# A four-layer model on one core: the shared expert's products in two parts with routing weights carried by the rows, and the first attention's maxima transposed by PE

## The chip, the cores and the metric

The kernel runs on one core of a Trainium2 chip. The metric is the device time of one execution in microseconds (us). Engines: PE (TensorE, matrix products), DVE (VectorE), ACT (ScalarE), POOL (GpSimd), SP (SyncE, which here only issues transfers). PE's clock has two levels, 1.2 and 2.4 GHz; the profile gives it as a share of the full one, so 0.50 or 1.00 in a stretch that lies at one of them.

## What is computed

Sixteen sequences of 56 tokens of width 256 go through two layers; each layer is a cross attention to 1500 context rows of width 128 and a feed-forward part, each behind a layer norm and with a residual. The change touches the first attention and the first feed-forward part, a mixture of 16 experts, of which each token takes two, with at most 128 tokens to an expert, beside a shared expert for all tokens. In the reference, cut to what matters here:

```python
s = jnp.einsum('bhqd,bhkd->bhqk', q, k) * SCALE          # 16 heads of 16
p = jax.nn.softmax(s, axis=-1)
ctx = jnp.einsum('bhqk,bhkd->bhqd', p, v)
...
scores = jnp.sqrt(jax.nn.softplus(xt @ gate_w.T))
_, idx = jax.lax.top_k(scores + gate_b, K)               # K = 2 of E = 16
w = jnp.take_along_axis(scores, idx, axis=1)
w = w / jnp.sum(w, axis=1, keepdims=True)
...                                                      # e, posc, valid: expert, place in it, pos < 128
buf = jnp.zeros((E, CAP, D)).at[e, posc].add(x_pairs)
h = jax.nn.silu(einsum('ecd,eid->eci', buf, W1)) * einsum('ecd,eid->eci', buf, W3)
out = jnp.einsum('eci,edi->ecd', h, W2)
y = (out[e, posc] * (w.reshape(-1) * valid)[:, None]).reshape(T, K, D).sum(axis=1)
shared = (jax.nn.silu(xt @ Ws1.T) * (xt @ Ws3.T)) @ Ws2.T
return y + shared
```

## The kernel before

The whole model is one program of phases, one behind the other, with a barrier between them. Each engine has its own written order of instructions, and the engines meet at semaphores only (`wait_ge` on one, `then_inc` on the other).

**First attention** (`phase_attention0`). One step of the loop handles one batch p: its 1484 keys in 12 tiles s (the last of 76), and, in the same step, the maxima of the scores of batch p + 1, which that batch's softmax needs first. The maxima come from products of the high parts alone (`maxima`, `pre`, three banks of PSUM, 24 units of 112 rows, which are two heads by 56 queries); DVE reduces each unit to a column (`maximum`, `mpart`) and the three chunks to `mcol`, 112 rows by 8 pairs of heads. At the end of a step (s = 10) the maxima must come from rows into columns, spread over the places of the queries: DVE writes `dm`, eight diagonal matrices with minus the maxima on them (one operation of 896 columns), and PE multiplies each with a selecting matrix of 112 rows, `sel` (`max_rows`, line 1651, eight products into `pre`); DVE adds the result to the queries (`QM`, line 1843), and only then can the scores of batch p + 1 start. Behind `max_rows` PE makes the denominators of batch p - 1 (line 1695), the last value products, and the next step's scores and maxima. At s = 2 DVE copies the output sums of batch p - 1 from PSUM (`osum`, line 1821); the denominators, the first value products of batch p and POOL's division wait for that copy. ACT makes the exponentials (line 1747) and the high parts of the keys (line 1735).

**Expert layer** (`phase_moe`). PE makes the router's logits and the first part (128 of the 176 hidden columns) of the shared expert's two input products; DVE works out the routing in about 50 small dependent operations; then comes the shared expert's second part (48 columns, `shared_part(1)`), gated by DVE through tanh from ACT. POOL scatters the token rows, each with the number of its token pair behind its 256 values, to the expert buffers in DRAM in 16 indirect transfers (line 2118), after the index vector `su` (line 2338). SP loads an expert's 128 rows at a time (lines 2093 and 2099). Between the shared expert's second part and the first expert PE makes the shared output: for each of 8 token tiles a product of 128 rows (line 2168) and one of 48 rows (line 2169) into one of two banks; DVE adds each to the residual `x` (line 2356), and PE waits for all eight. One product of 32-bit floats appears as two instructions.

In the loop over the experts PE transposes the rows (line 2181), makes gate and up products (line 2189), transposes the gated values (lines 2198, 2199) and makes the output products (lines 2205 and 2206); ACT copies the result, halved, to `ye` (line 2255), and POOL scatters it back by the pair numbers in `slot_pair` (line 2125). When all is stored, SP gathers the two rows of each token in four transfers (line 2105, two for each half of the tokens), and DVE adds them to `x` with their routing weights `w` in 16 operations (line 2390), each waiting for the one before.

The lines that the change touches are 1649 to 1654, 1742 to 1747, 1817 to 1836, 2096 to 2169, 2255, 2341 and 2354 to 2390.

Of the kernel before, what the change touches and what calls it, by code (L numbers as in the profile page):

```python
# [27 lines left out]
P = 128  # L28
# [1491 lines left out]
def first_keys(nc, g, ctx):  # L1520
# [5 lines left out]
    g.sel32, g.den1 = sb("sel32", [2 * NQ, 4, P]), sb("den1", [P, P])  # L1526
# [27 lines left out]
def phase_attention0(nc, g):  # L1554
# [16 lines left out]
    with ExitStack() as ctx:  # L1571
# [7 lines left out]
        sel32, den1, sel = g.sel32, g.den1, sb("sel", [QP, 4, P], F32R)  # L1579
        mpart, mcol, dm = sb("mpart", [QP, 3, 8]), sb("mcol", [QP, 8]), sb("dm", [QP, 8, QP], F32R)  # L1580
# [6 lines left out]
        pre_psum, pre_max, m_ready, dm_ready, mrow, qm_ready = [  # L1587
            N(n) for n in ("pre_psum", "pre_max", "m_ready", "dm_ready", "mrow", "qm_ready")]
# [37 lines left out]
        def _(pe):  # L1626
# [20 lines left out]
            def max_rows(b):  # L1647
                pe.wait_ge(dm_ready, b + 1)
                for half in range(2):
                    for r in range(4):  # L1650
                        mm = pe.matmul(pre[:, half, r * QP:(r + 1) * QP], sel[:, r, :], dm[:, 4 * half + r, :],
                                       start=(r == 0), stop=(r == 3), skip_group_check=True)
                    mm.then_inc(mrow, 1)
# [75 lines left out]
        def _(act):  # L1729
# [7 lines left out]
            def step(p, i, pair):  # L1737
                for s in range(NK):
                    if s == 0 and held(p + 1):
                        high(p + 1, 1 - i, 0)  # L1740
                        high(p + 1, 1 - i, 1)
                    if held(p):
# [59 lines left out]
        def _(dve):  # L1802
# [12 lines left out]
            def step(p, i, pair):  # L1815
                for s in range(0, NK, 2):
                    if s == PV and held(p - 1):
                        dve.wait_ge(p_used, NK * p)
                        if later(p - 1):
                            dve.wait_ge(o_ready, p - 1)  # L1820
                        dve.tensor_copy(osum[:, :], ob[:, 0:4 * NQ]).then_inc(o_copied, 1)
# [3 lines left out]
                    if s == NK - 2 and held(p + 1):  # L1825
# [4 lines left out]
                        dve.wait_ge(m_ready, b + 1)  # L1830
                        if later(b):
                            dve.wait_ge(mrow, 2 * b)
                        dve.scalar_tensor_tensor(out=dm[:, :, :], in0=mcol[:, :].unsqueeze(2).broadcast_to([QP, 8, QP]),
                                                 scalar=-1.0,
                                                 in1=g.ident[0:QP, 0:QP].unsqueeze(1).broadcast_to([QP, 8, QP]),
                                                 op0=ALU.mult, op1=ALU.mult).then_inc(dm_ready, 1)
# [184 lines left out]
def phase_moe(nc, g):  # L2021
# [7 lines left out]
    with ExitStack() as ctx:  # L2029
# [8 lines left out]
        su, slot_pair = sb("su", [TT, 2 * NT], U32), sb("slot_pair", [P, E], U32)  # L2038
        rows = sb("rows", [TT, 2, NT, D + 1])
# [3 lines left out]
        xe = [sb(f"xe{i}", [P, D + 1]) for i in range(2)]  # L2043
# [10 lines left out]
        rows_ready, scattered, pair_ready = N("rows_ready"), N("scattered"), N("pair_ready")  # L2054
# [11 lines left out]
        SPLIT = [(0, E // 2), (E // 2, E)]  # L2066
        from_ = lambda e, least: not isinstance(e, int) or e >= least
# [12 lines left out]
        def _(sp):  # L2080
# [13 lines left out]
            with sp.Fori(0, E // 2 - 1) as u:  # L2094
                for i in range(2):
                    e = 2 * u + i
                    sp.wait_ge(xT_psum, e + 1)
                    sp.wait_ge(pair_ready, e + 1)
# [9 lines left out]
        def _(pool):  # L2108
# [6 lines left out]
            pool.wait_ge(steps, 28)  # L2115
            for t in range(NT):
# [5 lines left out]
            for e in range(E):  # L2122
                pool.wait_ge(pair_ready, e + 1)
# [8 lines left out]
        def _(pe):  # L2132
# [30 lines left out]
            shared_part(1)  # L2163
            pe.wait_ge(sh_steps, 8)
            for t in range(NT):
                if t >= 2:
                    pe.wait_ge(sh_added, t - 1)
                pe.matmul(ps[5 + t % 2][0:TT, 0:D], hs[0][:, t * TT:(t + 1) * TT], w2a[:, E, :], start=True, stop=False)
                pe.matmul(ps[5 + t % 2][0:TT, 0:D], hs[1][0:FB, t * TT:(t + 1) * TT], w2b[:, E, :],
                          start=False, stop=True).then_inc(sh_out, 1)  # L2170
            pe.wait_ge(sh_added, NT)
# [47 lines left out]
        def _(act):  # L2219
# [16 lines left out]
            def step(n, pair, i):  # L2236
# [13 lines left out]
                if at_stage(n, 3):  # L2250
                    e = n - 3
                    act.wait_ge(y_psum, e + 1)
                    if from_(n, 5):
                        act.wait_ge(y_stored[1 - i], 16 * (pair - 2 + i))
                    act.activation(ye[1 - i][:, :], bY[1 - i][:, 0:D], ACT.Copy, scale=0.5).then_inc(y_ready, 1)
# [9 lines left out]
        def _(dve):  # L2265
# [75 lines left out]
            dve.tensor_tensor(a3(w), a3(w), den[:, :].unsqueeze(1).broadcast_to([TT, 2, NT]), ALU.mult).then_inc(side, 1)  # L2341
# [12 lines left out]
            for t in range(NT):  # L2354
                dve.wait_ge(sh_out, t + 1)
                dve.scalar_tensor_tensor(out=g.x[:, t, :], in0=ps[5 + t % 2][0:TT, 0:D], scalar=0.5, in1=g.x[:, t, :],
                                         op0=ALU.mult, op1=ALU.add).then_inc(sh_added, 1)

            def step(n, pair, i):
                if at_stage(n, 0):  # L2360
                    dve.wait_ge(x_in[i], 16 * pair + 16)
                    dve.tensor_copy(slot_pair[:, n:n + 1] if isinstance(n, int) else slot_pair[:, bass.ds(n, 1)],
                                    xe[i][:, D:D + 1]).then_inc(pair_ready, 1)
                    dve.wait_ge(xT_psum, n + 1)
# [20 lines left out]
            for t in range(NT):  # L2385
                for k in range(2):
                    dve.wait_ge(gathered[t // 4], 32)
                    if t or k:
                        dve.wait_ge(summed, 2 * t + k)
                    dve.scalar_tensor_tensor(out=g.x[:, t, :], in0=yg[:, k, t, :], scalar=w[:, k, t:t + 1],  # L2390
                                             in1=g.x[:, t, :], op0=ALU.mult, op1=ALU.add).then_inc(summed, 1)
# [251 lines left out]
def build(nc, a, out):  # L2643
    with ExitStack() as ctx:
# [17 lines left out]
        g.xbuf = nc.dram_tensor("xbuf", [E * CAP + 2 * T, D + 1], F32).ap()  # L2662
# [127 lines left out]
```

## Time and profile before

| | |
|---|---|
| median of three runs | 2241.15 us (2239.74 to 2242.74) |
| profiled execution | 2241.21 us |
| its span, first to last instruction | 2239.4 us |
| PE, DVE, ACT, POOL busy, share of the span | 90%, 77%, 55%, 56% |
| mean granted clock of PE | 0.946 |
| first attention | about 847 to 1231 us |
| expert layer | about 1268 to 1389 us |

The shares are means over stages with different limits, so they say little on a change that touches two of them. More is to be had from the stretches: how long each engine was busy in one, which clock PE was granted, what ended each engine's idle time (the timeline writes it in brackets: us idle, and what released the engine), and when a transfer landed. "<-" stands between what an instruction writes and what it reads; x8 is a count of merged instructions.

### The profile page before, as it was taken

What the parts mean: (1) busy time and instruction counts of PE and PEld (TensorE: products, weight loads), DVE (VectorE), ACT (ScalarE), POOL (GpSimd) and SP (SyncE); (2) the same over time, 40 slices, a digit from 0 to 9 for tenths busy, and PEclk for the clock granted to TensorE, in tenths of its full rate; (3) what the DMA queues carried; (4) which work ended last, traced back from release to release, by engine and by line L of the source; (5) the groups of instructions that cost most, each with busy time, mean ns of one, the idle gap of its engine ahead of it and who ended that gap; (6) DMA issues with size and microseconds to landing.
All of it is one profiled execution on the core that took longest, in us unless ns stands there. A gap on an engine that the chain in (4) does not pass through costs nothing. (4 is left out here: it accounts for less than half of the span.)

```text
span 2239.4 us, 48991 instructions
## 1 busy us (share of the span) xinstructions
PE 2004.3 (90%) x17910; PEld 1649.8 (74%) x17910; DVE 1730.4 (77%) x2549; ACT 1229.3 (55%) x2124; POOL 1258.4 (56%) x1031
## 2 busy tenths in 40 slices
PE   6999999999999767999988785878999999999775
PEld 3788788878887555777777543657999999999763
DVE  5788888788888666888886434859899999999577
ACT  2788888888888513565655212664444444444443
POOL 0666666666666404545452041544898989898450
PEclk9999999999999866999999777989999999999988
DMA  2524222332332322434341343584222323231230
GB/s 87 175 99 167 113 113 112 153 128 98 130 135 115 129 73 90 176 126 168 133 153 58 116 135 90 158 209 143 102 102 103 109 94 116 81 118 38 90 128 17
DMA packets 117615, 262.18 MB, mean 117 GB/s; under 512 B 48033, under 2 KB 87106, under 8 KB 108338
## 3 DMA queue, kind: packets, MB, share of 16 engines
q1 hardware_dynamic: 113634, 248.88, 31.7%
q10 hardware_dynamic: 2304, 7.34, 0.8%
q0 software_dynamic: 1536, 3.94, 0.5%
q8 instruction: 105, 1.72, 0.3%
q14 instruction: 36, 0.29, 0.0%
HBM read 154.89 MB, written 109.20 MB: 118 GB/s over the span
## 5 line engine op out<-in xcount | busy, mean ns | idle before, releaser
L384 DVE TENSOR_REDUCE rk<-n_sq 128x1024 f32 (+2 forms) x384 | 465.8, 1213 | 124.1 <-ACT n_sq L332 121.6
L332 ACT ACTIVATE n_sq<-n_slot 128x1024 f32<-128x1024 f32 (+1 forms) x384 | 394.4, 1027 | 135.5 <-PE n_slot L292 126.3
L290 PE MATMUL n_slot<-n_wh,n_yh 128*128 128x512 f32 (+1 forms) x768 | 318.6, 415 | 2.0 <-PEq L485 2.0
L292 PE MATMUL n_slot<-n_wh,n_yl 128*128 128x512 f32 (+1 forms) x768 | 303.4, 395 | 0.0
L291 PE MATMUL n_slot<-n_wl,n_yh 128*128 128x512 f32 (+1 forms) x768 | 302.0, 393 | 0.0
L1441 POOL TENSOR_TENSOR p_S<-p_S,a_mb 128x896 f32<-128x896 f32 x94 | 255.3, 2754 | 68.0 <-ACT a_mb L1486 68.0
L1813 DVE TENSOR_REDUCE a_mpart<-a_pre 112x1 f32<-112x512 f32 (+1 forms) x384 | 238.7, 668 | 46.5 <-PE a_pre L1644 43.5
L1441 POOL TENSOR_TENSOR a_S<-a_S,a_mb 128x896 f32<-128x896 f32 (+1 forms) x89 | 240.7, 2741 | 39.5 <-ACT a_mb L1486 39.5
L1747 ACT ACTIVATE a_pr<-a_sc 128x896 f32<-128x896 f32 x192 | 171.8, 917 | 150.7 <-PE a_sc L1673 150.7
L264 POOL TENSOR_TENSOR n_khat<-n_kb,n_rs 128x240 f32<-128x240 f32 x192 | 114.7, 597 | 234.7 <-DVE n_rs L399 234.6
L1499 ACT ACTIVATE p_S<-p_S 128x896 f32<-128x896 f32 x96 | 91.5, 953 | 161.3 <-POOL p_S L1441 158.0
L1499 ACT ACTIVATE a_S<-a_S 128x896 f32<-128x896 f32 x96 | 91.0, 952 | 153.1 <-POOL a_S L1441 146.6
L292 PEld LDWEIGHTS n_slot<-n_wh,n_yl 128*128 128x128 f32 (+1 forms) x768 | 142.7, 186 | 35.4
L1250 PE MATMUL a_ring<-a_Qh,a_yh 128*128 128x448 f32 (+1 forms) x384 | 155.6, 405 | 12.4 <-DVE a_y L1352 5.6
L1262 PEld LDWEIGHTS a_ob<-a_y,p_S 128*128 128x128 f32 (+1 forms) x1344 | 163.9, 193 | 2.7
L1262 PE MATMUL a_ob<-a_y,p_S 128*128 128x129 f32 (+1 forms) x1344 | 165.1, 276 | 0.0
L1262 PEld LDWEIGHTS a_ob<-a_y,a_S 128*128 128x128 f32 (+1 forms) x1344 | 161.6, 191 | 4.3 <-issue 1.9
L1262 PE MATMUL a_ob<-a_y,a_S 128*128 128x129 f32 (+1 forms) x1344 | 163.0, 275 | 1.7 <-issue 1.7
L290 PEld LDWEIGHTS n_slot<-n_wh,n_yh 128*128 128x128 f32 (+1 forms) x768 | 143.0, 186 | 29.2 <-issue 2.3
L291 PEld LDWEIGHTS n_slot<-n_wl,n_yh 128*128 128x128 f32 (+1 forms) x768 | 143.8, 187 | 26.7
L251 POOL TENSOR_TENSOR n_kb<-n_kb,n_kbias 128x256 f32<-128x256 f32 x192 | 141.6, 737 | 5.8 <-ACT n_kb L346 5.8
L1251 PE MATMUL a_ring<-a_Ql,a_yh 128*128 128x448 f32 (+1 forms) x384 | 141.4, 368 | 0.0
(395 smaller groups left out, 4729.9 us busy)
## 6 DMA issues: line engine op xcount, KB each, us to landing
vdram<-n_v SPq DMA_DIRECT2D x16, 1632.0 KB, 5.3
a_v<-vdram SPq DMA_DIRECT2D x16, 1632.0 KB, 6.7
kTdram<-n_kT SPq DMA_DIRECT2D x16, 1484.0 KB, 5.0
a_kT<-kTdram SPq DMA_DIRECT2D x16, 1484.0 KB, 7.5
n_yT<-in_ctxT SPq DMA_DIRECT2D x16, 750.0 KB, 9.1
yhdram<-n_yh SPq DMA_DIRECT2D x16, 750.0 KB, 6.4
yldram<-n_yl SPq DMA_DIRECT2D x16, 750.0 KB, 8.5
a_yh<-yhdram SPq DMA_DIRECT2D x16, 750.0 KB, 4.2
```

The source lines that it names most:

```text
L251: pool.tensor_tensor(kb[0:n, k % KB, :], kb[0:n, k % KB, :], kbias[0:n, :], ALU.add)\
L290: pe.matmul(dst, high, wh[:, cols], start=True, stop=False)
L291: pe.matmul(dst, high, wl[:, cols], start=False, stop=False)
L292: mm = pe.matmul(dst, low, wh[:, cols], start=False, stop=True)
L332: act.activation(sq[0:n, w, :], slot[w][0:n, :], ACT.Square).then_inc(slot_free, 1)
L384: dve.tensor_reduce(g.rk[0:n, b, j, 8 * s:8 * s + 8], sq[0:n, (2 * j + s) % 3, :].rearrange("p (h d) -> p h d", h=8), X, ALU.add)\
L1250: pe.matmul(dst, high, Qh[i][:, cols], start=True, stop=False)
L1262: mm = pe.matmul(ob[k][:, (q - lo) * (C + 1):(q - lo + 1) * (C + 1)], S[k_][0:n, j, q * P:(q + 1) * P], y1[k_][0:n, j, :], start=(j == 0 a ...
L1441: pool.tensor_tensor(S[1 - i][0:n, j, :], S[1 - i][0:n, j, :], (mb2 if last else mb)[0:n, :], ALU.subtract)\
L1499: act.activation(S[1 - i][0:n, j, :], S[1 - i][0:n, j, :], ACT.Exp).then_inc(p_ready, 1)
L1747: act.activation(pr[0:n, s % 4, :, :], sc[s % 2][0:n, :, 0:HALF], ACT.Exp).then_inc(p_ready, 1)
L1813: dve.tensor_reduce(mpart[:, chunk, k:k + 1], pre[0:QP, unit % 3, 0:hi - lo], X, ALU.max).then_inc(pre_max, 1)
```

## The change

In the first attention the diagonal matrices go. PE transposes `mcol` to 8 rows by 112 columns in a free place of `pre`, DVE copies that to `mT`, and the eight spreading products read `mT` with selecting matrices of eight rows, which carry the minus sign. The copy of the output sums moves from DVE to ACT, ahead of the exponential of tile 2.

In the expert layer the shared output gets four whole banks, two token tiles in each. All eight products of 128 rows come before those of 48 rows; DVE adds two tiles at a time. A row carries a second extra value, half its routing weight, already divided by the sum; ACT multiplies an expert's result with it instead of with 0.5, and the last sums become four plain additions of four tiles each. POOL's scatter waits for the weights also, and the waits on `pair_ready` count two copies per expert.

```diff
             def max_rows(b):
-                pe.wait_ge(dm_ready, b + 1)
+                pe.wait_ge(m_ready, b + 1)
+                pe.transpose(turned, mcol[:, :], g.ident[0:QP, 0:QP]).then_inc(mT_psum, 1)
+                pe.wait_ge(mT_ready, b + 1)
                 for half in range(2):
                     for r in range(4):
-                        mm = pe.matmul(pre[:, half, r * QP:(r + 1) * QP], sel[:, r, :], dm[:, 4 * half + r, :],
+                        mm = pe.matmul(pre[:, half, r * QP:(r + 1) * QP], sel[:, 4 * half + r, :], mT[:, :],
                                        start=(r == 0), stop=(r == 3), skip_group_check=True)
                     mm.then_inc(mrow, 1)
...
+                    if s == PV and held(p - 1):
+                        act.wait_ge(p_used, NK * p)
+                        if later(p - 1):
+                            act.wait_ge(o_ready, p - 1)
+                        act.activation(osum[:, :], ob[:, 0:4 * NQ], ACT.Copy).then_inc(o_copied, 1)
...
-                    if s == PV and held(p - 1):
-                        dve.wait_ge(p_used, NK * p)
-                        if later(p - 1):
-                            dve.wait_ge(o_ready, p - 1)
-                        dve.tensor_copy(osum[:, :], ob[:, 0:4 * NQ]).then_inc(o_copied, 1)
...
-                        dve.wait_ge(m_ready, b + 1)
+                        dve.wait_ge(mT_psum, b + 1)
                         if later(b):
                             dve.wait_ge(mrow, 2 * b)
-                        dve.scalar_tensor_tensor(out=dm[:, :, :], in0=mcol[:, :].unsqueeze(2).broadcast_to([QP, 8, QP]),
-                                                 scalar=-1.0,
-                                                 in1=g.ident[0:QP, 0:QP].unsqueeze(1).broadcast_to([QP, 8, QP]),
-                                                 op0=ALU.mult, op1=ALU.mult).then_inc(dm_ready, 1)
+                        dve.tensor_copy(mT[:, :], turned).then_inc(mT_ready, 1)
...
-        rows = sb("rows", [TT, 2, NT, D + 1])
+        su, slot_pair, slot_w = sb("su", [TT, 2 * NT], U32), sb("slot_pair", [P, E], U32), sb("slot_w", [P, E])
+        rows = sb("rows", [TT, 2, NT, D + 2])
...
+        SHARED = (0, 5, 6, 7)
...
-                    sp.wait_ge(pair_ready, e + 1)
+                    sp.wait_ge(pair_ready, 2 * e + 2)
...
             pool.wait_ge(steps, 28)
+            pool.wait_ge(w_ready, 1)
...
             pe.wait_ge(sh_steps, 4)
             shared_part(1)
+            pe.wait_ge(steps, 22)
+            shared_out = lambda t: ps[SHARED[t // 2]][0:TT, t % 2 * D:(t % 2 + 1) * D]
+            for t in range(NT):
+                pe.matmul(shared_out(t), hs[0][:, t * TT:(t + 1) * TT], w2a[:, E, :], start=(t % 2 == 0), stop=False,
+                          skip_group_check=True)
             pe.wait_ge(sh_steps, 8)
             for t in range(NT):
-                if t >= 2:
-                    pe.wait_ge(sh_added, t - 1)
-                pe.matmul(ps[5 + t % 2][0:TT, 0:D], hs[0][:, t * TT:(t + 1) * TT], w2a[:, E, :], start=True, stop=False)
-                pe.matmul(ps[5 + t % 2][0:TT, 0:D], hs[1][0:FB, t * TT:(t + 1) * TT], w2b[:, E, :],
-                          start=False, stop=True).then_inc(sh_out, 1)
-            pe.wait_ge(sh_added, NT)
+                mm = pe.matmul(shared_out(t), hs[1][0:FB, t * TT:(t + 1) * TT], w2b[:, E, :], start=False, stop=True,
+                               skip_group_check=True)
+                if t % 2 == 1:
+                    mm.then_inc(sh_out, 1)
+            pe.wait_ge(sh_added, NT // 2)
...
+                    act.wait_ge(pair_ready, 2 * e + 2)
                     if from_(n, 5):
                         act.wait_ge(y_stored[1 - i], 16 * (pair - 2 + i))
-                    act.activation(ye[1 - i][:, :], bY[1 - i][:, 0:D], ACT.Copy, scale=0.5).then_inc(y_ready, 1)
+                    act.activation(ye[1 - i][:, :], bY[1 - i][:, 0:D], ACT.Copy,
+                                   scale=slot_w[:, e:e + 1] if isinstance(e, int) else slot_w[:, bass.ds(e, 1)]).then_inc(y_ready, 1)
...
-            dve.tensor_tensor(a3(w), a3(w), den[:, :].unsqueeze(1).broadcast_to([TT, 2, NT]), ALU.mult).then_inc(side, 1)
+            dve.scalar_tensor_tensor(out=rows[:, :, :, D + 1], in0=a3(w), scalar=0.5,
+                                     in1=den[:, :].unsqueeze(1).broadcast_to([TT, 2, NT]), op0=ALU.mult,
+                                     op1=ALU.mult).then_inc(w_ready, 1)
...
+            for m in range(NT // 2):
+                dve.wait_ge(sh_out, m + 1)
+                xs = g.x[:, 2 * m:2 * m + 2, :]
+                dve.scalar_tensor_tensor(out=xs, in0=ps[SHARED[m]][0:TT, :].rearrange("p (a n) -> p a n", a=2), scalar=0.5,
+                                         in1=xs, op0=ALU.mult, op1=ALU.add).then_inc(sh_added, 1)
...
+                    dve.tensor_copy(slot_w[:, n:n + 1] if isinstance(n, int) else slot_w[:, bass.ds(n, 1)],
+                                    xe[i][:, D + 1:D + 2]).then_inc(pair_ready, 1)
...
+            for n in range(2):
+                tiles = slice(4 * n, 4 * n + 4)
+                dve.wait_ge(gathered[n], 32)
                 for k in range(2):
-                    dve.wait_ge(gathered[t // 4], 32)
-                    if t or k:
-                        dve.wait_ge(summed, 2 * t + k)
-                    dve.scalar_tensor_tensor(out=g.x[:, t, :], in0=yg[:, k, t, :], scalar=w[:, k, t:t + 1],
-                                             in1=g.x[:, t, :], op0=ALU.mult, op1=ALU.add).then_inc(summed, 1)
+                    if k:
+                        dve.wait_ge(summed, 2 * n + 1)
+                    dve.tensor_tensor(g.x[:, tiles, :], g.x[:, tiles, :], yg[:, k, tiles, :], ALU.add).then_inc(summed, 1)
...
-    sel = (row[None, None, :] == HD0 * (2 * np.arange(4)[None, :, None] + col // NQ) + HD0 - 1).astype(np.float32)
+    pair = np.arange(8)
+    sel = -((pair[:, None, None] == pair[None, :, None]) & (row[None, None, :] == 2 * HD0 * (pair[None, :, None] % 4) + HD0 - 1))\
+        .astype(np.float32)
```

## Rows read from the trace of the kernel before

**Rows 1.** Busy time by stretch: us, busy (instructions) of each engine, PEclk, DMA.

```profile
986.00:1009.00 23.00, 21.68 (x622) 17.72 (x626) 20.39 (x34) 14.83 (x18) 12.41 (x9) 1.00 0.41 147
...
1296.00:1300.00 4.00, 3.61 (x10) 0.98 (x8) 0.00 (x0) 0.35 (x1) 3.09 (x4) 1.00 0.98 347
...
1305.00:1310.00 5.00, 5.00 (x10) 2.19 (x10) 1.27 (x3) 0.00 (x0) 4.07 (x5) 0.50 0.31 92
...
1331.00:1345.00 14.00, 14.00 (x61) 8.37 (x60) 5.92 (x21) 5.17 (x20) 4.87 (x5) 1.00 0.30 94
```

**Rows 2.** Timeline, DVE, attention: start us, us, instruction, [us idle <-releaser].

```profile
980.63 1.09 DVE L1833 SCALAR_TENSOR_TENSOR a_dm<-a_mcol,ident 112x896 fp32r<-112x896 f32 x1
...
1002.00 0.18 DVE L1828 TENSOR_REDUCE a_mcol<-a_mpart 112x8 f32<-112x24 f32 x1
1002.30 1.09 DVE L1833 SCALAR_TENSOR_TENSOR a_dm<-a_mcol,ident 112x896 fp32r<-112x896 f32 x1
1004.14 1.16 DVE L1843 TENSOR_TENSOR a_QM<-a_pre,a_QH 128x448 fp32r<-128x448 f32 x2 [0.74 <-PE a_pre L1651]
...
1009.56 0.38 DVE L1821 COPY a_osum<-a_ob 128x224 f32<-128x224 f32 x1
1010.40 1.95 DVE L1813 TENSOR_REDUCE a_mpart<-a_pre 112x1 f32<-112x512 f32 x3 [0.46 <-PE a_pre L1644]
```

**Rows 3.** Timeline, PE, same stretch of the attention.

```profile
1002.87 0.27 PE L1673 MATMUL a_sc<-a_QM,a_kl 64*76 64x224 f32 x2
1003.45 1.10 PE L1651 MATMUL a_pre<-a_dm,a_sel 112*128 112x112 f32 x8 [0.31 <-DVE a_dm L1833]
```

**Rows 4.** Timeline, PE, from the shared expert's second part to the first expert.

```profile
1291.04 8.57 PE L2146 MATMUL m_ps<-l_xnT,m_w 128*48 128x448 f32 x16 [5.88 <-DVE a_y L2353]
1302.71 1.20 PE L2168 MATMUL m_ps<-m_w2a,a_y 128*112 128x256 f32 x2 [3.10 <-DVE a_y L2353]
...
1319.56 1.19 PE L2169 MATMUL m_ps<-m_w2b,a_y 48*112 48x256 f32 x2
1321.27 1.11 PE L2181 MATMUL m_ps<-ident,m_xe 128*128 128x128 f32 x4 [0.52 <-DVE x L2356]
```

**Rows 5.** DVE's timeline; line 2093: ns min/median/max, first to last start us.

```profile
1288.01 0.17 DVE L2338 CAST m_su<-m_sidx 112x16 uint32<-112x16 f32 x1
...
1288.43 0.17 DVE L2341 TENSOR_TENSOR m_w<-m_w,m_den 112x16 f32<-112x16 f32 x1
...
L2093 SPq DMA_DIRECT2D m_xe<-xbuf x2: 328/380/432, 1310.7 to 1311.1; - x2
...
DMA to landing us min/median/max: 1.9/2.2/2.4
```

**Rows 6.** Line 2105; the last sums in DVE's timeline; line 1888.

```profile
L2105 SPq DMA_DIRECT2D m_rows<-ypairs x4: 348/484/490, 1374.4 to 1375.9; - x4
...
DMA to landing us min/median/max: 3.8/6.2/7.9
...
1379.94 9.31 DVE L2390 SCALAR_TENSOR_TENSOR x<-m_rows,m_w,x 112x256 f32<-112x256 f32 x16 [13.25 <-DMA m_rows<-ypairs]
...
L1888 DVE TENSOR_TENSOR x<-x,a_bo x1: 2285/2285/2285, 1233.0 to 1233.0; 112x2048 f32<-112x2048 f32 x1
```

**Rows 7.** Timeline, PE, in the loop over the experts.

```profile
1340.34 0.60 PE L2205 MATMUL m_ps<-m_w2a,m_heT 128*128 x2
1340.86 0.70 PE L2206 MATMUL m_ps<-m_w2b,m_heT 48*128 x2
1341.49 0.44 PE L2181 MATMUL m_ps<-ident,m_xe 128*128 128x128 f32 x2
```

**Rows 8.** Single lines: ns min/median/max, first and last start us, forms.

```profile
L965 PE MATMUL q_tp<-ident,l_xn x128: 257/259/288, 1407.2 to 1482.1; 112*128 112x112 f32 x128
...
L2282 DVE COPY m_lg<-m_ps x1: 291/291/291, 1274.4 to 1274.4; 112x128 f32<-112x128 f32 x1
```

**Rows 9.** Timeline, ACT, attention.

```profile
1010.25 1.74 ACT L1747 ACTIVATE a_pr<-a_sc 128x896 f32<-128x896 f32 x2 [0.70 <-PE a_sc L1673]
```

## What the change does to the time: a prediction

> **What bounds the kernel now.** I read the page first, then the busy time by stretch, then each engine's timeline in the two stages that the diff touches, and last the times to landing of the transfers between them. The change has two halves that share nothing: the first attention, a loop over 16 batches in which PE and DVE hand work to each other, and the expert layer, in which three engines and the DMA take turns.
>
> In the attention both engines look full: in 23 us PE is busy for 21.68 and DVE for 20.39 [rows 1]. Which of them sets the pace is read from the short waits. DVE stands idle 0.74 us before its sums of QM and 0.46 after its copy of the output sums, both times for PE [rows 2]. PE stands idle 0.31 us before the products that spread the maxima, for DVE's a_dm [rows 3]. So at this seam the path runs: last maximum, a_mcol, a_dm on DVE; then spreading products, denominators, next scores and first maxima on PE; and back to DVE. All that PE does between the last scores and the next maxima is on the path; of DVE's work, only what lies ahead of the spreading products.
>
> In the expert layer PE ends the shared expert's second input part at 1291.04 + 8.57 = 1299.61, sits idle 3.10 us until DVE has gated it, runs 32 output instructions until 1320.75, and starts the first expert at 1321.27, released by DVE's last sum [rows 4]. The tokens were there long before: their loads are issued at 1310.7 and 1311.1 and land 1.9 to 2.4 us later, so at 1312.6 and 1313.5 [rows 5]. The shared expert is late by 8 us. Behind the experts DVE waits for the gathered rows and then makes 16 dependent sums, 9.31 us in all [rows 6].
>
> **Shared expert by parts.** Eight output products (16 instructions) of the first part now follow 1299.61 at once, into four banks, where PE idles today; the other eight need DVE's gating, which ends before 1302.71 as now. Today one instruction costs (1319.56 - 1302.71) / 30 = 0.56 us at a granted clock of 0.50, the lower level, 1.2 GHz [rows 1, 4]; PE had idled just before. Afterwards nothing is idle between the input part, which ended at the upper level (1.00 in 1296 to 1300 [rows 1]), and the products. At that level two instructions of this width take 0.52 us with 128 rows and 0.63 with 48 [rows 7]: 8 x 0.52 + 8 x 0.63 = 9.2 us, so PE ends at 1308.8 and DVE's last of four sums of 512 columns (about 0.7 us; 2048 took 2.285 [rows 6]) at 1309.6. That is hidden under the tokens' way, which is late next.
>
> That way grows: POOL's scatter waits for the weight column too, which is written two operations after the index vector, at 1288.60 instead of 1288.18 [rows 5], so by 0.42 us. Queued behind this wait on POOL are the 16 scatters, behind them SP's token loads and the experts: all move by 0.42. A row grows by four bytes in 1028; I cost that at nothing. The first load lands at 1313.05, the first expert starts about 1313.15 and is **8.1 us earlier**. For its clock I assume no change. The copy of slot_w (some 0.17 us, as other DVE operations of few columns [rows 5]) and ACT's new wait lie in a loop in which PE is busy for 14.00 of 14 us [rows 1], so they cost nothing; without PE as cover it would be 16 x 0.17 = 2.7 us.
>
> **The last sums.** The rows come weighted from ACT and are added by four sums of 1024 columns: 2.285 / 2 + 0.08 = 1.22 us each [rows 6]. Two need the first two transfers (here today at 1379.9, when DVE starts); two need the last, which lands at 1375.9 + 7.9 = 1383.8. The first two are done by 1382.4, so the transfer is late next: 1383.85 + 2 x 1.24 = 1386.35 against 1379.94 + 9.31 = 1389.25, **2.9 us**. The expert layer gains 11.0 together; 8 to 13 with a landing or the clock of the experts' start somewhat off.
>
> **Maxima transposed by PE.** Removed from the path: a_dm, 1.09 us. Added: PE's transpose, a DVE copy of 112 columns and two hand-overs. But the transpose can't start when a_mcol is ready, at 1002.18: it stands behind PE's scores, whose last pair starts at 1002.87 [rows 2, 3]. That pair's 224 columns stream for 0.1 us at 2.4 GHz; a change in the number of rows costs about 0.63 - 0.52 = 0.11 [rows 7]; so the transpose begins at 1003.08. One of 112 columns takes 0.26 [rows 8]; a hand-over from PE to DVE I take at 0.05; 128 columns out of PSUM took DVE 0.291 [rows 8], 112 then 0.27; and PE follows DVE in 0.06 (a_dm ended at 1003.39, the products began at 1003.45 [rows 2, 3]). 1003.08 + 0.26 + 0.05 + 0.27 + 0.06 = 1003.72 against 1003.45: **0.27 later**. The trace of before has neither this transpose nor products of so few rows. Low bound: no price for rows and a copy of 0.17 as for 16 columns [rows 5], 1003.51. High: twice the price for rows, the dearest transpose (0.288 [rows 8]) and the copy of 224 columns (0.38 [rows 2]), 1003.96.
>
> Behind it the eight-row products leave the array arranged otherwise than the denominators want it. The way back from 48 to 128 rows lies within the same 0.63 and in the two transposes after it [rows 7]; I take 0.15, between nothing and 0.25. That is 0.42 us a step, bounds 0.06 and 0.76, in 15 steps; in the first, where PE has no scores, the transpose starts at once and some 0.3 is won. **15 x 0.42 - 0.3 = 6.0 us lost**, bounds 0.6 and 11.1.
>
> The Trainium skill, TensorE: Matmul & The Clock Gate, section LDWEIGHTS (loading the stationary operand), says that a weight load takes time by its columns and that its rows don't matter. By it the rows would have no price of their own on the way back, and the loss would be 15 x 0.27 - 0.3 = 3.8. In this trace the 48-row pair took 0.11 us more than the 128-row pair of the same width, so I keep the row.
>
> **Sums copied by ScalarE.** DVE's 0.38 us leave a place behind which DVE idles 0.46 for PE: nothing is won [rows 2]. On ACT the copy (0.4 as on DVE) stands before the exponential that starts at 1010.25 after 0.70 us idle [rows 9]: hidden. Queued behind it are that exponential and PE's products on it; without the gap it would cost 16 x 0.4 = 6.4. The cast of sel, twice as wide, runs once, before the first maxima: at most its 0.6 us, which I leave out.
>
> **The sum.** The profiled execution took 2241.21 us (span 2239.4 and 1.8 around it), the median of the three 2241.15; what holds for one holds for the other. 2241.2 - 8.1 - 2.9 + 6.0 = **2236.2 us**.
>
> **Rivals.**
> A. Rows have no price and the hand-overs are short: 0.15 us a step, 2.0 in all, 2241.2 - 11.0 + 2.0 = 2232.2. For it: weights of one product can load under another. Against: rows 7. The skill's rule on weight loads, above, leads this way. Chance 0.25.
> B. Each of the eight few-row products waits for its weights: (0.63 - 0.52) / 2 = 0.055 each, 0.44 a step, 6.6 in all, 2236.2 + 6.6 = 2242.8: slower than before. It is so as soon as a step loses over (11.0 + 0.3) / 15 = 0.75. For it: PE runs them back to back today, 1.10 us for eight [rows 3], with no slack to hide a load. Against: the 0.11 in rows 7 may be paid once per change, not per product. Chance 0.12.
> C. The lower clock comes under the shared products all the same: 32 x 0.56 from 1299.6 is 1317.5, with the last sum 1318.3, so 3.0 won instead of 8.1, 2241.3. For it: PE was busy for 5.00 of 5 us there and was granted 0.50 [rows 1]. Against: no idle time comes ahead of them. Chance 0.10.
> D. DVE bounds the attention after all: 1.09 + 0.38 - 0.27 = 1.20 a step, 18 in 15 steps, 2241.2 - 18 - 11 = 2212. For it: 20.39 of 23 us busy. Against: its waits for PE. Chance 0.05.
>
> **How the numbers follow.** The forecast has 0.45, with 2 us to either side; 0.03 stay for what I don't see. The runs of before spread over 3.0 us, so about 0.2%, 4.5 us, is what can be told from no change: faster means under 2236.7. Over half of the forecast, A and D lie there, with some of the rest 0.57. The other part of the forecast, C and most of B lie within: 0.40. Slower 0.03. The range goes from A's lower part to B: 2230.5 to 2242.8; D and the worst of B are left out.
>
> **What would show it.** Right: steps of about 22.1 us where an undisturbed one takes 21.67 now (a_dm at 980.63 to a_dm at 1002.30 [rows 2]); PE idle for DVE's copy instead of a_dm; shared products without a gap ahead of them; a first expert released by a DMA, 8 us nearer to the first scatter; last sums that end 2.5 us behind the last landing. Wrong: steps of 21.7 or less (A, D), of 22.5 and more (B), a granted clock of 0.50 under the shared products (C).

## The result, and the profile after

The changed kernel took 2246.8 us (median; 2240.6 to 2248.1) beside 2240.4 (2235.0 to 2245.5) for the kernel before: ratio 1.0024, 95% interval [1.0013, 1.0034]. It is slower here, where 2236.2 was forecast; measured once more (below) it took 2242.3, which can't be told from before. That it isn't faster holds in both. Its profiled execution took 2243.45 us, one of its quicker ones: the trace shows 2.2 us of the loss, and some 4 us more of the medians' difference are in no trace.

Laid side by side, the two traces give the loss and the gain by stage. ACT's instructions stand 0.3 us earlier than before at the attention's start and 13.7 later behind it: 14.0 us are lost there. In the expert layer 11.0 are won back: 8.1 up to the first expert, 3.4 behind the last, less 0.5 in the loop between. Behind it the two run alike, within 0.4.

**The expert layer** came out as forecast. PE's and DVE's timelines of the changed kernel (columns as in rows 4 and 2; the attention makes all times 13.7 us later):

```profile
1304.68 8.45 PE L2148 MATMUL m_ps<-l_xnT,m_w 128*48 128x448 f32 x16 [5.87 <-DVE a_y L2363]
1313.06 3.71 PE L2169 MATMUL m_ps<-m_w2a,a_y 128*112 128x256 f32 x16
1316.70 3.70 PE L2173 MATMUL m_ps<-m_w2b,a_y 48*112 48x256 f32 x16
1326.88 1.09 PE L2187 MATMUL m_ps<-ident,m_xe 128*128 128x128 f32 x4 [6.48 <-DMA m_xe<-xbuf]
...
1320.44 0.69 DVE L2367 SCALAR_TENSOR_TENSOR x<-m_ps,x 112x512 f32<-112x512 f32 x1 [0.17 <-PE m_ps L2173]
...
1386.46 2.48 DVE L2404 TENSOR_TENSOR x<-x,m_rows 112x1024 f32<-112x1024 f32 x2 [13.69 <-DMA m_rows<-ypairs]
1389.44 2.48 DVE L2404 TENSOR_TENSOR x<-x,m_rows 112x1024 f32<-112x1024 f32 x2 [0.49 <-DMA m_rows<-ypairs]
```

The shared products follow the input part without a gap, and what PE waits for ahead of the first expert is now a DMA, not DVE's sum as in rows 4. The last sums wait for transfers twice, and little work is left behind the second.

**The attention** lost at the seam of the maxima what was forecast. PE's and DVE's timelines (compare rows 3 and 2):

```profile
1031.54 0.26 PE L1676 MATMUL a_sc<-a_QM,a_kl 64*76 64x224 f32 x2
1031.73 0.26 PE L1650 MATMUL a_pre<-ident,a_mcol 112*8 112x112 f32 x1
1032.44 1.10 PE L1654 MATMUL a_pre<-a_mT,a_sel 8*128 8x112 f32 x8 [0.45 <-DVE a_mT L1836]
1033.47 0.65 PE L1698 MATMUL a_pre<-a_osum,a_den 128*128 128x224 f32 x2
...
1030.66 0.18 DVE L1831 TENSOR_REDUCE a_mcol<-a_mpart 112x8 f32<-112x24 f32 x1
1032.12 0.26 DVE L1836 CAST a_mT<-a_pre 8x112 fp32r<-8x112 f32 x1 [1.28 <-PE a_pre L1650]
1033.13 1.16 DVE L1843 TENSOR_TENSOR a_QM<-a_pre,a_QH 128x448 fp32r<-128x448 f32 x2 [0.74 <-PE a_pre L1654]
```

The column of maxima is ready at 1030.84, but the transpose starts at 1031.73, behind the scores, and PE then idles 0.45 us for DVE's copy. From the last scores to the spreading products it is 0.90 us (0.58 in rows 3). Behind the eight spreading products the first denominator product comes 0.09 later than before, and the second another 0.04. Undisturbed steps, from QM to QM, take 22.11 us; 21.67 before.

That makes 15 x 0.44 = 6.6 us of 14.0. The rest is idle time of PE that the forecast has no term for. The groups by line give the loop of both kernels (busy us, mean ns | idle us before, and what ended it); first before, then after:

```profile
L1673 PE MATMUL a_sc<-a_QM,a_kl 64*128 64x224 f32 x720 | 100.6, 274 | 2.7 <-issue 2.7
L1686 PE MATMUL a_ob<-a_pr,a_v 128*17 128x56 f32 (+1 forms) x5632 | 87.8, 213 | 9.7 <-issue 9.7
```

```profile
L1676 PE MATMUL a_sc<-a_QM,a_kh 64*128 64x224 f32 x720 | 106.3, 290 | 1.2 <-issue 1.2
L1676 PE MATMUL a_sc<-a_QL,a_kh 64*128 64x224 f32 x720 | 101.8, 277 | 0.4 <-issue 0.4
L1689 PE MATMUL a_ob<-a_pr,a_v 128*17 128x56 f32 (+1 forms) x5632 | 90.4, 215 | 14.4 <-issue 14.4
L1654 PE MATMUL a_pre<-a_mT,a_sel 8*128 8x112 f32 x124 | 17.5, 280 | 6.4 <-DVE a_mT L1836 6.4
```

"Issue" is idle time in which PE waited for nothing that the profile shows: 12.4 us before, 16.0 after, in 10 and 11 stalls of 0.4 to 3.2 us, all between 11 and 18 us after a QM. At the three longest of after (1.89, 2.87 and 1.84 us) the granted clock falls, once 1.3 us behind the stall and twice in its last us; at the fourth, of 1.79 us, it stays. Busy time by stretch of the changed kernel (columns as in rows 1): the first of these stalls, the stretch of lower clock behind it, and those of the other two:

```profile
903.00:905.10 2.10, 0.24 (x19) 0.08 (x7) 0.85 (x2) 0.00 (x0) 0.10 (x1) 1.00 1.00 418
906.50:909.80 3.30, 3.30 (x80) 2.83 (x76) 2.47 (x4) 1.83 (x2) 0.00 (x0) 0.50 0.05 18
...
1142.00:1148.80 6.80, 5.83 (x106) 5.16 (x110) 3.47 (x6) 1.83 (x2) 0.00 (x0) 0.50 0.03 10
...
1193.20:1196.50 3.30, 3.19 (x26) 2.92 (x28) 1.67 (x3) 0.86 (x1) 0.00 (x0) 0.50 0.03 5
```

Three stretches at the lower level, 13.7 us together, where before has one of 3.4. A step with such a stretch is longer than 22.11 plus its stalls by 0.79, 2.27 and 1.35 us; before's by 1.17: 3.2 us more. So 6.6 (seam) + 3.6 (stalls) + 3.2 (clock) = 13.4 of 14.0.

### The profile page after: what moved, and what is told of

Read it like the earlier page. It is cut to its first block and busy times, and to the rows that moved or that the text cites. A ratio compares the mean times of both kernels' runs of the same rounds, so it can differ in the third digit from the quotient of the medians.

```text
span 2241.7 us, 49043 instructions
## 1 busy us (share of the span) xinstructions
PE 2001.8 (89%) x17923; PEld 1654.9 (74%) x17926; DVE 1710.4 (76%) x2533; ACT 1234.2 (55%) x2140; POOL 1257.7 (56%) x1031
```

## The experiments

Medians with the ratio to the kernel before, run beside each; from each trace, all in us, the attention's loop (15 steps, from the first QM to the last), its undisturbed step, PE's issue stalls in it and the time at the lower clock.

| kernel | us | ratio, interval | loop | step | issue | low clock |
|---|---|---|---|---|---|---|
| before | 2240.4 |  | 339.1 | 21.67 | 12.4 | 3.4 |
| after | 2246.8 | 1.0024 [1.0013, 1.0034] | 353.0 | 22.11 | 16.0 | 13.7 |
| after, again | 2242.3 | 1.0004 [0.9993, 1.0015] | 351.2 | 22.11 | 14.0 | 13.7 |
| expert half | 2229.5 | 0.9948 [0.9928, 0.9969] | 338.9 | 21.67 | 11.2 | 6.8 |
| attention half | 2255.0 | 1.0058 [1.0034, 1.0082] | 350.8 | 22.13 | 15.0 | 6.8 |
| after, sums copied by DVE | 2239.9 | 1.0004 [0.9988, 1.0020] | 349.5 | 22.11 | 14.2 | 6.8 |
| expert half, sums copied by ACT | 2230.3 | 0.9945 [0.9928, 0.9961] | 336.6 | 21.66 | 10.2 | 3.4 |
| before, small loads | 2225.0 | 0.9930 [0.9909, 0.9952] | 324.3 | 21.65 | 0 | 0 |
| after, small loads | 2222.8 | 0.9920 [0.9898, 0.9941] | 332.4 | 22.13 | 0 | 3.4 |
| expert half, later seam | 2233.8 | 0.9975 [0.9961, 0.9990] | 340.9 | 21.93 | 10.3 | 6.8 |
| expert half, idle transpose | 2232.9 | 0.9969 [0.9955, 0.9983] | 342.1 | 21.66 | 15.1 | 3.4 |
| expert half, 32 transposes ahead | 2237.9 | 0.9986 [0.9974, 0.9999] | 339.3 | 21.67 | 11.9 | 3.4 |
| expert half, 96 transposes ahead | 2245.4 | 1.0009 [0.9991, 1.0026] | 342.1 | 21.66 | 12.0 | 10.2 |
| expert half, spaced loads | 2214.5 | 0.9880 [0.9863, 0.9896] | 325.6 | 21.66 | 1.1 | 0 |
| after, spaced loads | 2227.5 | 0.9940 [0.9925, 0.9956] | 333.7 | 22.12 | 1.9 | 0 |
| after, spaced, transpose in the scores | 2224.1 | 0.9927 [0.9903, 0.9951] | 329.3 | 21.81 | 1.7 | 0 |
| expert half, spaced, a_dm in halves | 2215.6 | 0.9886 [0.9862, 0.9911] | 322.5 | 21.28 | 2.4 | 0 |

**The halves by themselves.** Each half of the diff alone, the other as before.

> The expert layer's half of the change alone: the attention is as before. In the trace of the changed kernel the expert layer starts 13.7 us later than before and ends 2.7 us later, so this half wins 11.0. Theory 1 (the loss in the attention is 0.44 us a step at the seam of the maxima, 6.6 in all, and the rest longer stalls of PE of the kind that the profile calls issue, which come while keys and values are loaded): 2240.4 - 11.0 = 2229.4 us, and the attention's issue stalls over 0.39 us sum to about 12.4 us as before. Theory 2 (the stalls differ by chance from execution to execution): the same time, with a sum of stalls anywhere from 9 to 16 us.

> The attention's half of the change alone, with the expert layer as before. Theory 1 (the halves add up, and the attention costs 13 us, 7 at the seam and the rest in longer stalls and the lower clock behind them): 2240.6 + 13 = 2253.6 us, within 3; stalls of 13.5 to 16 us. Rival (the stalls of the changed attention were high by chance): 2247 to 2249, stalls of 10 to 12.5.

The expert half won 2240.9 - 2229.5 = 11.4 us; the attention half lost 2255.0 - 2241.4 = 13.6. They add up to 2.2 lost, between the two measurements of the whole, 1.4 and 6.4. The loop shows the attention's loss more sharply than the medians: 349.5 to 353.0 us in the four traces with the new maxima and whole loads, 336.6 to 339.1 in the three with before's maxima. That is 12.9 us in the mean, 6.3 more than the seam.

**Is it the copy on ACT?** The diff's two copy hunks taken back, or made alone; and the whole change once more.

```diff
-                        act.activation(osum[:, :], ob[:, 0:4 * NQ], ACT.Copy).then_inc(o_copied, 1)
+                        dve.tensor_copy(osum[:, :], ob[:, 0:4 * NQ]).then_inc(o_copied, 1)
```

> The whole change, except that the copy of the output sums is DVE's again. Theory 1 (the seam of the maxima and the stalls that move with it; the copy ends 5.8 us behind QM on either engine): 2246.8 us, within 1.5. Rival (the copy on ACT delays the first value products and so the loads and the stalls): 2242 or less.

> The changed kernel once more, beside the next three on one chip, to see whether the 6.9 us by which it stood above the kernel with the copy on DVE (2239.9, over a spread of 14 us) belong to the copy. If they do: 2246.8 within 1.5. If the stalls and the stretches of lower clock that follow them differ that much between executions and chips: 2240 to 2244.

> The expert half and the copy of the output sums on ACT; the maxima go by a_dm as before. Theory 1 (the seam and its stalls cost the attention 13 to 17 us, the copy nothing): 2229.5 as without the copy, steps of 21.67. Rival (the copy on ACT moves ACT's later work and with it loads and stalls): about 7 more, 2236.

With before's maxima the copy on ACT changes nothing (2230.3 beside 2229.5). With the new maxima, 2239.9 by itself is where the rival put it; but the unchanged kernel came out at 2242.3 the second time, the two overlap over a spread of 9 to 14 us, and the first 2246.8 was at the upper end of what that kernel does. No cost of the copy shows; one of 2 us would not.

**Do the stalls need the loads?** Whole loads for the first batches only.

```diff
-    sp.dma_start(g.kT[:, :, :], g.kTdram[b]).then_inc(g.kT_in, 16)
+    n = SEQ0 if isinstance(b, int) and b == 0 else 8
+    sp.dma_start(g.kT[:, :, 0:n], g.kTdram[b][:, :, 0:n]).then_inc(g.kT_in, 16)
...
+    n = NK * H * (HD0 + 1) if isinstance(b, int) and b < 2 else 16
```

> The changed kernel, but in the first attention only the first keys and the first two batches of values are loaded whole; of every later batch 8 key columns and 16 value columns, so the later batches are computed from the first ones' data. All waits and all PE instructions stay. Theory 1 (PE's issue stalls, 16.0 us in the profiled execution, are instruction transfers that are held up by the loads of keys and values; three stretches of the lower clock, 13.7 us long, follow from them): the stalls shrink to under 3 us, no lower clock in the loop, steps of 22.1 throughout, and the time is 2246.8 - 13 - 5 = about 2228 us or less. Rival, theory 3 (PE's longer instruction stream stalls whatever else moves): stalls stay at 13 to 16 us and the time within 3 us of 2246.8.

> The kernel before with the same edit: later batches load 8 key columns and 16 value columns only. Theory 1: the issue stalls, 12.4 us, shrink to under 3 us, the one stretch of the lower clock in the loop goes, and the time is 2240.4 - 10 - 2 = about 2228; steps of 21.7 throughout. The difference to the changed kernel with the same edit is then the sum that the prediction made, 0.44 x 15 - 11.0 = -4.4 us: the changed one is faster by that. Theory 3: the time stays within 3 us of 2240.4 and the changed kernel is slower by 5 here too.

No stall is left in either kernel; the groups by line, after with small loads, then before with small loads:

```profile
L1691 PE MATMUL a_ob<-a_pr,a_v 128*17 128x56 f32 (+1 forms) x5632 | 87.1, 214 | 0.0
L1656 PE MATMUL a_pre<-a_mT,a_sel 8*128 8x112 f32 x124 | 17.5, 280 | 6.4 <-DVE a_mT L1838 6.4
```

```profile
L1688 PE MATMUL a_ob<-a_pr,a_v 128*17 128x56 f32 (+1 forms) x5632 | 86.4, 213 | 0.0
L1653 PE MATMUL a_pre<-a_dm,a_sel 112*128 112x112 f32 x124 | 17.6, 284 | 4.4 <-DVE a_dm L1835 4.4
```

So all of the stalls need the loads: 16 us of before's time hang on them and 20 to 24 of the changed kernel's. With them away the medians put the changed kernel ahead by 2.2 us (4.4 expected), but their intervals overlap, so that isn't settled. The loop is clearer: 332.4 us beside 324.3, 8.1 longer instead of 12.9. Of the 8.1, one stretch of lower clock costs 1.5, which leaves the seam's 6.6. (That stretch lies at a step's start, behind no stall; the second trace of the changed kernel has one too. Their cause is open.)

What is late shows in the DMA queues, one of which carries instructions, 16 KB at a time. In the same step the changed kernel's transfer of instructions starts 11.05 us behind QM, amid a load; with small loads 8.00 us behind it, alone. Queues in 902.7 to 904.0 of the changed kernel, and in 899.2 to 900.9 with small loads (packets, MB, share of 16 engines):

```profile
q1 hardware_dynamic: 48, 0.52, 98.1%
q8 instruction: 1, 0.02, 4.6%
```

```profile
q8 instruction: 1, 0.02, 5.2%
q1 hardware_dynamic: 81, 0.00, 2.4%
```

PE's timeline has the stall at just that time; the transfer ended at 903.7, PE went on at 905.1:

```profile
902.46 0.78 PE L1689 MATMUL a_ob<-a_pr,a_v 128*17 128x56 f32 x46
905.13 0.46 PE L1689 MATMUL a_ob<-a_pr,a_v 128*17 128x56 f32 x18 [1.89 <-issue]
```

The profile doesn't name the engine for which this queue works, but the stalls do: all 113 of 0.39 us and more, in the fifteen traces that have any, end 1.1 to 1.6 us behind the end of one of its 16 KB transfers, of which there are four or five a step. With small loads the loop has as many transfers and no stall.

**Why are they longer after the change?** Either the seam, now later, or PE's stream, now longer by a transpose a step. DVE's column reduced three times more (later seam); a transpose of a constant where PE idles for a_dm; and the same transpose 32 or 96 times once, ahead of the loop.

```diff
+                        for n in range(3):
+                            dve.tensor_reduce(mcols[n][:, :], mpart[:, :, :].rearrange("p c g -> p g c"), X, ALU.max)
```

```diff
+                pe.wait_ge(pre_max, UB * b + UB)
+                pe.transpose(pre[0:8, 2, 4 * NQ:4 * NQ + QP], g.ident[0:QP, 0:8], g.ident[0:QP, 0:QP])
                 pe.wait_ge(dm_ready, b + 1)
```

> The expert half with before's attention, and the seam made later without a PE instruction: DVE reduces the column of maxima three times more into tiles that nobody reads, 3 x 0.18 = 0.54 us ahead of a_dm, about what the changed kernel's seam costs (0.45). Steps of 21.67 + 0.5 = 22.2, 15 x 0.5 = 7.5 us, 2237. If a later seam makes the stalls longer too, they sum to 13.5 to 16 us and the time is 2241 or more; if only the stream's shift does, 10 to 12.5 and 2237.

> The expert half with before's attention, and one transpose more a step on PE: a constant of 112 x 8 into the free place of the maxima's third bank, ahead of the wait for a_dm, where PE stands idle for 0.31 us. It makes PE's instruction stream as long as the changed one's without its wait. If the longer stalls of the changed kernel (sums of 16.0, 13.8 and 14.2 us in three traces, against 12.4, 11.2 and 10.3 with before's attention) come from that shift of the stream: 13.5 to 16 us of stalls, 2234 or more. If not: 10 to 12.5, and 2229.5 to 2231 with steps of at most 21.75.

> The expert half with before's attention, and 32 transposes of a constant once, ahead of the attention's loop: PE's stream is moved once by 64 instructions, no step gets longer. If the length of the stalls hangs on where in the stream a transfer of instructions ends: a sum outside 10 to 12.5 us, either way, with other places. If it hangs on the number of instructions a step: 10 to 12.5 us, 2229 to 2232 us (32 transposes cost at most 3 us, where PE waits for keys anyway).

> The same with 96 transposes, 192 instructions. If the places count: a sum outside 10 to 12.5 us and other places of the stalls than with 32. If the number of instructions a step counts: 10 to 12.5 us, 2229 to 2236 us.

The later seam left the stalls alone: 10.3 us. Its price was 0.26 us a step, not the 0.5 expected, for the three operations took 0.36 together and overlapped with the fourth; so the test is of 0.26, less than the change's 0.44. 15 x 0.26 = 3.9 of the 4.3 us by which it is slower than the expert half. The idle transpose left the step at 21.66 and made the stalls longer, by line:

```profile
L1675 PE MATMUL a_sc<-a_QM,a_kh 64*128 64x224 f32 x720 | 105.4, 287 | 1.5 <-issue 1.5
L1675 PE MATMUL a_sc<-a_QL,a_kh 64*128 64x224 f32 x720 | 100.9, 274 | 0.4 <-issue 0.4
L1688 PE MATMUL a_ob<-a_pr,a_v 128*17 128x56 f32 (+1 forms) x5632 | 89.3, 214 | 13.2 <-issue 13.2
```

That is 15.1, as in the four traces with the new maxima (14.0 to 16.0), against 10.2 to 12.4 in four traces without. Its time, 2232.9, is 3.5 above the expert half's, between what was expected with longer stalls and without. The 32 transposes moved the stalls to other places (of the five longest, none stands where it stood), but their sum is 11.9, and with 96 it is 12.0: no more than without. So by the traces, one for each of these edits, longer stalls go with one more transpose on PE in every step, and neither with a seam 0.26 us later nor with a single shift of the stream. How the added transpose lengthens them is open; the loop has 65 or 66 of the 16 KB transfers in every kernel here.

The times of the two shifts are less plain: 2237.9 and 2245.4, 8.4 and 15.9 above the expert half, where 2229 to 2232 and 2229 to 2236 were expected if the number of instructions a step counts. Ahead of the loop, from DVE's cast of `sel` to the first QM, the transposes cost 2.6 and 9.3 us (25.5 and 32.2 beside 22.9). The loops took 339.3 and 342.1, beside 336.6 to 339.1. So of the remaining 5.8 and 6.6 us no more than a part is seen in the traces; the rest is not settled.

**Spaced loads.** Keys in three parts, each as its third of the buffer comes free; values in four, behind products 3, 5, 7 and 9.

```diff
+                    for c in range(3):
+                        sp.wait_ge(k_low, 3 * (p + 1) + c + 1)
+                        load_key_part(sp, g, p + 2, c)
...
+                    for c, used in enumerate((3, 5, 7, 9)):
+                        sp.wait_ge(p_used, NK * p + used)
+                        load_value_part(sp, g, p + 1, 1 - i, c)
```

> The expert half alone, with before's attention, but keys loaded in three parts as each third of the buffer comes free and values in four parts, behind products 3, 5, 7 and 9 of a step: the same bytes, no load longer than about 2 us. Theory 1 (PE's issue stalls are instruction transfers that wait until a load of 6 to 8 us has drained): stalls from 12.4 us to under 4, no or one stretch of lower clock, 2229.5 - 9 - 2 = about 2218; the bound is 2225.0 - 11.0 = 2214, from the kernel with small loads. Rival (what counts is how busy the DMA is, not how long one load is): stalls stay at 9 to 13 us, about 2229.

> The changed kernel with the same loads in parts. Theory 1: stalls under 4 us here too, steps of 22.12, so slower than the expert half with spaced loads by 15 x 0.45 = 6.8 us: about 2225. If the stalls that the change adds have another cause than the loads, the difference is 14 to 17 us: 2232 or more.

The stalls are nearly gone with the same bytes; by line, for the expert half with spaced loads:

```profile
L1700 PE MATMUL a_ob<-a_pr,a_v 128*17 128x56 f32 (+1 forms) x5632 | 87.1, 213 | 1.2 <-issue 1.1
L1665 PE MATMUL a_pre<-a_dm,a_sel 112*128 112x112 f32 x123 | 17.5, 285 | 4.4 <-DVE a_dm L1847 4.4
```

That the DMA is busy isn't enough for a stall. The queue of the loads from 880 to 1190 us, in the expert half, then in this kernel (packets, MB, share of 16 engines):

```profile
q1 hardware_dynamic: 5760, 44.49, 40.0%
```

```profile
q1 hardware_dynamic: 20856, 45.25, 50.4%
```

The queue is busier here. A part lands 3.6 (values) or 4.1 us (keys) after its issue, where a whole load took 6.9 and 7.7. The edit also moves the loads within the step, so whether their length or their place counts isn't separated.

This kernel, 2214.5 us, beats both: 26 us below before. The changed attention stays 13 us behind it by the medians, which is nearer to the expectation's 14 to 17 for another cause than the loads than to its 6.8. The traces say otherwise: the loop costs 8.1 more, of which 0.45 x 15 = 6.8 are the seam. The other 5 us of the medians are not settled. These are medians of five and six executions, and executions differ elsewhere too: at the attention's start, where both kernels have had the same code, the trace of the one is 5.1 us ahead of the other's.

**The seam itself.** The transpose between the halves of the last scores; and, with before's maxima, a_dm in two operations.

```diff
+                    if half == 1 and turning:
+                        turn(b + 1)
```

```diff
+                        for half in range(2):
+                            eight = slice(4 * half, 4 * half + 4)
```

> The changed kernel with spaced loads, and the transpose of the maxima moved between the two halves of the last scores, so that DVE's copy to mT lies beside PE's second half. Theory 1 (0.45 us a step is PE's place in the queue and its idle time for the copy): the idle time of 0.45 goes, two changes of the rows come, steps of 21.75 to 21.9 instead of 22.12, 2227.5 - 15 x 0.3 = 2223. Rival (the transpose itself and the change of the rows are the price, wherever it stands): steps of 22.1, 2227.

> The expert half with before's maxima and spaced loads (2214.5), and a_dm written in two operations of four matrices, each released by itself. Theory 1 (a_dm is on the path: PE idles 0.31 us for it): the first half is done half a us sooner, the idle time goes from 0.31 to 0.1 or less, steps of 21.4 to 21.5, 2214.5 - 15 x 0.2 = 2211.5. Rival (the end of the scores is the limit and a second operation costs DVE as much as it wins): 21.67, 2214.5.

In the first the idle time is gone and the loop is 4.4 us shorter, but the step, 21.81, is still above 21.67. PE's timeline shows why:

```profile
1044.53 0.27 PE L1694 MATMUL a_sc<-a_QL,a_kh 64*76 64x224 f32 x2
1044.63 0.27 PE L1694 MATMUL a_sc<-a_QM,a_kl 64*76 64x224 f32 x2
1044.83 0.26 PE L1664 MATMUL a_pre<-ident,a_mcol 112*8 112x112 f32 x1
1045.02 0.33 PE L1694 MATMUL a_sc<-a_QM,a_kh 64*76 64x224 f32 x2
1045.18 0.27 PE L1694 MATMUL a_sc<-a_QL,a_kh 64*76 64x224 f32 x2
1045.29 0.27 PE L1694 MATMUL a_sc<-a_QM,a_kl 64*76 64x224 f32 x2
1045.54 1.10 PE L1670 MATMUL a_pre<-a_mT,a_sel 8*128 8x112 f32 x8
```

Starts of scores are 0.10 apart; into the transpose, which has 112 rows instead of 64, it takes 0.20, out of it 0.19. With a_dm in halves the step fell by 0.38, more than expected, to 21.28, but the time did not follow (2215.6 beside 2214.5): its 15 steps took 3.1 us less in the trace, the stalls 1.3 more, and so few executions don't resolve the rest.

## Why the prediction was wrong

- **First expert**: forecast 1313.15 in before's times; 1326.88 - 13.66 = 1313.22. Right, with the mechanism forecast: the released-by-DMA row stands there. The products' clock was 1.00 (rival C fell), and they took 3.7 us for each half, not 4.2 and 5.0: the sum had taken for every pair what rows 7 show in a loop where the number of rows changes. The error did no harm, since the tokens came later still.
- **Last sums**: forecast to end 2.5 us behind the last landing; 1391.92 against 1389.41. Right. Expert layer: 11.0 forecast, 11.0 in the trace, 11.4 by itself.
- **Seam**: forecast 0.27 + 0.15 = 0.42 us a step, measured 0.32 + 0.09 + 0.04 = 0.45, and 0.44 by the steps. Right, and each part within 0.08: the hand-over to DVE took 0.13 instead of 0.05. Rivals A (nothing for rows) and D (DVE bounds) fell with it.
- **Rival B** gave a slower kernel at 2242.8 by eight products that each wait for their weights. The time came near by luck, the mechanism didn't: the eight start 0.11 apart and take 1.10 us, as in rows 3.
- **Copy on ACT**: nothing that shows, as forecast.
- **The step that failed** is the attention's loss, 15 x 0.42 - 0.3 = 6.0 us with bounds 0.6 and 11.1. It measured 14.0 in the trace and 13.6 by the attention half alone. Its seam was right, but it multiplied the undisturbed step, 21.67 against 22.09, by 15, and so put at nothing, without a reason, any change in what makes other steps longer. 12.4 us of issue stalls stood in the trace of before, unquoted and without a term. With the new maxima they grew, and the time at the lower clock with them: 3.6 + 3.2 us in the profiled execution, 6.3 us beyond the seam in the mean of the traces' loops, 13.6 - 6.6 = 7.0 by the attention half alone. Without the whole loads most of this excess is gone: the loop loses 8.1 us with small loads and with spaced ones. It decides the sign: 2240.4 - 11.0 + 6.6 = 2236.0 is an estimate of the time without. The range ended at 2242.8 since nothing in it could move the stalls. Why one more transpose a step lengthens them stays open.

On the rows' price: the Trainium skill, TensorE: Matmul & The Clock Gate, section LDWEIGHTS, says that rows don't matter to a weight load. Within a run of equal products the trace agrees, 3.71 us for sixteen with 128 rows and 3.70 for sixteen with 48. At a change of rows there is a price all the same, 0.2 instead of 0.1 us from start to start. At the seam, taking rows 7 for a price paid once at a change was right.

## What to carry to other kernels

Sum up a stage by its disturbed steps too: idle time that the profile puts to nothing ("issue") is a cost that an edit can move, and it needs a term and a range of its own. Where an engine runs a long unrolled stream beside large loads, try the loads in parts, spread over the step: here that was worth 15 us, more than either half of the change. Compare edits to such a stream by the stage's own time in the traces as well as by medians: up to the attention and behind the expert layer, where the edits change next to nothing, these traces differ by up to 5.5 and 5.3 us.

## What the runs showed of the hardware

A transfer of instructions of 16 KB that meets a load of 1.5 MB can hold PE up for 0.4 to 3.2 us, and the stalls vanish when the loads do. The lower clock is a second price: at stalls of 1.89, 2.87 and 1.84 us in the changed kernel's trace the granted clock fell to 0.50 for 3.4 to 6.8 us, though PE was busy for 3.30 of 3.30, 5.83 of 6.80 and 3.19 of 3.30 us of these stretches; a stall of 1.79 us had no such fall. In the attention's loops of all the traces, 17 of 19 falls come at a stall of 1.4 to 3.2 us, between 1.2 us before its end and 1.9 behind it; two come at none. And a change of the number of rows on PE costs about 0.1 us once, not per product: 0.19 instead of 0.10 from 64 to 112 rows and back, 0.20 instead of 0.11 from 8 to 128. Some of these starts wait for a semaphore too; the one back from 112 to 64 rows doesn't.
